# Packed loads, smaller GpSimd pieces, new roots for the norms, hand-placed tables and a new step order in a two-block AdaLN kernel

**Trace summary.** One profiled execution on the slowest core, in us unless ns is written; L12 is line 12 of the kernel. 1 busy time (PEld: TensorE's weight loads), 2 busy tenths in 40 slices (PEclk: granted clock), 3 DMA queues, 4 the chain that ended last, 5 costly groups with the idle time before them and its releaser, 6 DMA issues. The chain is left out here.

```text
span 216.4 us, 3500 instructions; the slowest of 8 cores (206.5 to 216.4 us)
## 1 busy us (share of the span) xinstructions
PE 177.7 (82%) x1221; PEld 139.5 (64%) x1221; DVE 139.8 (65%) x409; ACT 104.0 (48%) x200; POOL 67.0 (31%) x61
## 2 busy tenths in 40 slices
...
GB/s 93 247 288 300 348 232 11 0 0 195 3 2 5 0 0 198 2 0 3 1 100 18 365 6 3 0 5 0 2 0 0 3 0 0 0 2 0 3 0 24
DMA packets 5681, 13.30 MB, mean 61 GB/s; under 512 B 1152, under 2 KB 3104, under 8 KB 5280
## 3 DMA queue, kind: packets, MB, share of 16 engines
...
...
## 5 line engine op out<-in xcount | busy, mean ns | idle before, releaser
L964 DVE TENSOR_REDUCE mx<-bank 128x1 f32<-128x384 f32 (+3 forms) x44 | 25.9, 634 | 9.2 <-PE bank L1205 9.1
L752 ACT ACTIVATE PT<-bank 128x512 f32<-128x512 f32 x40 | 21.0, 601 | 13.4 <-PE bank L1227 13.4
L1141 PE MATMUL bank<-silu_c,wmod 128*128 128x1 f32 x96 | 14.5, 281 | 9.9 <-DMA wmod<-in_wmod 9.8
L1141 PEld LDWEIGHTS bank<-silu_c,wmod 128*128 128x128 f32 x96 | 14.8, 241 | 10.6 <-DMA wmod<-in_wmod 10.1
L1129 PE MATMUL bank<-h_hi,gua_hi 128*128 128x256 f32 x64 | 18.8, 294 | 1.5 <-issue 1.5
L1374 PE MATMUL bank<-ident_b 128*128 128x512 bf16 x55 | 17.1, 437 | 3.4 <-DVE att L992 1.2
L1130 PE MATMUL bank<-h_lo,gua_hi 128*128 128x256 f32 x64 | 18.1, 283 | 0.0
L1131 PE MATMUL bank<-h_hi,gua_lo 128*128 128x256 f32 x64 | 18.1, 282 | 0.0
L764 ACT ACTIVATE sg<-bank 128x256 f32<-128x256 f32 x20 | 7.5, 384 | 18.4 <-PE bank L1131 12.7
L606 POOL TENSOR_SCALAR_AFFINE_SELECT PT<-PT 128x512 f32<-128x512 f32 (+1 forms) x12 | 9.8, 822 | 19.2 <-ACT PT L752 19.1
L1201 PE MATMUL bank<-QKT 64*128 64x128 f32 (+3 forms) x64 | 12.5, 441 | 2.6 <-DVE mx L964 2.3
...
## 6 DMA issues: line engine op xcount, KB each, us to landing
...
```

What stands on the lines that cost most here:

```text
L752: last = a.activation(PT[:, slot, s], ps("st", b, g, u, s)[:], ACT.Exp)
L964: last = v.tensor_reduce(mx[:, group(b, g), t, 2 * i + s:2 * (i + n) - 1 + s:2], ps("mx", b, g, u, s)[:, 0:n * w].rearrange("p (j k) -> p ...
L1141: last = mm(ps("mod_mm", l, half, part)[:, j:j + 1], wmod_s[l][:, c, o:o + P], silu_c[:, l, c:c + 1], start=c == 0, stop=c == DC - 1)
```

**Old kernel.**

| what | value |
|---|---|
| time, median of 2 | 216.6 us (215.5 to 217.7) |
| profiled execution: its time, span of its slowest core | 218.19 us, 216.4 us |
| spans of the 8 cores | 206.5 to 216.4 us |
| mean granted TensorE clock of the cores | 0.913 to 0.967 |
| busy on the slowest core: PE, DVE, ACT, POOL | 177.7, 139.8, 104.0, 67.0 us |
| PE busy, clock, 0 to 20 us | 7.17 us, 1.00 |
| PE busy, clock, 20 to 40 us | 19.91 us, 0.83 |
| PE busy, clock, 40 to 60 us | 19.69 us, 0.74 |
| PE and DVE busy, clock, 180 to 200 us | 12.94 us, 16.95 us, 0.83 |
| ACT_TABLE_LOAD | 13 of 1.28 us |
| warm matmuls (L1374) | 55, 17.1 us |

**Task.**

```python
mod = (silu(L0_c) @ L0_wmod).reshape(2, 6, 1, 256)      # sa, ca, ga, sb, cb, gb; |ga|, |gb| at least 0.25
h = layernorm(x) * (1 + ca) + sa
x = x + ga * attention(h)          # 16 heads of 16; q, k RMS-normed, times gamma, rotary; causal softmax
h = layernorm(x) * (1 + cb) + sb
x = x + gb * (sparsify_2to4(silu(h @ w_gate) * (h @ w_up)) @ w_down)
# second block, own mod:
h = layernorm(x) * (1 + ca) + sa
x = x + ga * ssm(h)                # projection, causal conv of 4 taps, silu, dt = softplus, scan, gate, projection
h = layernorm(x) * (1 + cb) + sb
x = x + gb * (fwht(silu(h @ W1.T) * (h @ W3.T)) @ W2.T)
# rms: q * rsqrt(mean(q*q) + 1e-6); layernorm: (x - mean) / sqrt(var + 1e-5)
```

**Modification.**

- Inputs are packed: `head` (identity, c, first half of x) comes first, `wmodT`, `wqkv` in two parts, `consts` with all small arrays, then `x1` and the other modulation weights in blocks.
- The first modulation (step `mod_out 0 0 0`) is a multiply-and-sum on VectorE with transposed weights, in place of 16 TensorE matmuls.
- The root of the layer norm is a power of -0.5 on GpSimd (`ln_root`), and `ln_stats` is cut in two around it. `ln_T`, `ln_out` and `ln_lo` are cut into the two column chunks c.
- The root of the query and key norms starts from exp(-0.5 ln(x)) on ScalarE, with one Newton round behind it.
- GpSimd's long operations are issued as several of 512 columns.
- Two table sets are loaded by hand, where the set changes in ScalarE's order: 11 places in the new PLAN.
- Warm matmuls read a tile of ones and their places are new (54 in all); the last ones stand ahead of `ln_T 3 1 0`, where 3 stood between it and `gu_mm 3 1 0`.
- PLAN has a new order throughout.

```diff
+            load("head", first[:, 0:H_END + TPH * D], head)
+            load("wmodT", wmodT_s[:], wmodT)
+            for c in range(DC):
+                load(f"wqkv{c}", wq_raw[:, c], wqkv[:, c])
+            load("consts", cst[:], consts)
+            load("x1", first[:, H_END + TPH * D:], x1)
+            load("wmod0", wmod0_s[:, 0], wmod0[:, 0])
+            load("wmod1", wmod0_s[:, 1:4], wmod0[:, 1:4])
...
+            def ln_root(n, b):
+                pool.wait_ge(*done("ln_stats", n, b))
+                w, i = len(tiles_of(n, b)), nth[("ln_stats", n, b)] % 2
+                g.tensor_tensor(ln_rs[:, i, 0:w], ln_ve[:, i, 0:w], ln_half[:, 0:w], ALU.pow).then_inc(sig["ln_root"], 1)
...
+            def silu_T():
+                pe.wait_ge(*done("silu_c"))
+                claim(pe, "silu_T")
+                for c in range(DC):
+                    last = tr(ps("silu_T")[:, P * c:P * c + P], silu_c[:, 0, c:c + 1].broadcast_to([P, P]), ident)
...
             def mod_out(l, k, part):
+                if (l, k, part) == (0, 0, 0):
+                    dve.wait_ge(*done("silu_row"))
+                    dve.wait_ge(came["wmodT"], 16)
+                    for w in range(2):
+                        for c in range(DC):
+                            last = v.tensor_tensor_reduce(wmodT_s[:, w, c], wmodT_s[:, w, c], silu_row, 1.0, float(w), ALU.mult, ALU.add, modT[:, 0, w, c:c + 1])
...
-            def rsqrt(y, x, t):
-                link(v.tensor_scalar(y.bitcast(I32), x.bitcast(I32), -0.5, RSQRT_GUESS, ALU.mult, ALU.add))
-                for _ in range(3):
-                    link(v.tensor_tensor(t, y, y, ALU.mult))
-                    link(v.scalar_tensor_tensor(t, t, -0.5, x, ALU.mult, ALU.mult))
-                    link(v.scalar_tensor_tensor(y, t, 1.5, y, ALU.add, ALU.mult))
...
-                rsqrt(ln_rs[:, 0:w], ln_ve[:, 0:w], nt[:, 0:w])
-                for i, t in enumerate(ts):
-                    last = v.tensor_scalar(xn[:, b, t % TPH], X[:, t], mv[:, i, 0:1], ln_rs[:, i:i + 1], ALU.subtract, ALU.mult)
-                last.then_inc(sig["ln_stats"], 1)
+                v.tensor_scalar(ln_ve[:, i, 0:w], mv[:, i, 0:w, 1], LN_EPS, None, ALU.add).then_inc(sig["ln_stats"], 1)
+            def ln_norm(n, b):
+                dve.wait_ge(*done("ln_root", n, b))
...
+                for j, t in enumerate(tiles_of(n, b)):
+                    last = v.tensor_scalar(xn[:, b, t % TPH], X[:, t], mv[:, i, j, 0:1], ln_rs[:, i, j:j + 1], ALU.subtract, ALU.mult)
...
+            def rms_exp(b):
+                tables_of(SET_LOG)
+                act.wait_ge(*done("rms_mean", b))
+                y = rms_of(qk_rs, b)
+                link(a.activation(y, rms_of(qk_ss, b), ACT.Ln))
+                a.activation(y, y, ACT.Exp, scale=-0.5).then_inc(sig["rms_exp"], 1)
...
-                g.tensor_tensor(lo, whole, hi.bitcast(F32), ALU.subtract).then_inc(split_low, 1)
+                for o in range(0, 4 * D, 2 * D):
+                    cols = slice(o, o + 2 * D)
+                    last = g.tensor_tensor(lo[:, cols], whole[:, cols], hi[:, cols].bitcast(F32), ALU.subtract)
+                last.then_inc(split_low, 1)
...
+            def tables_of(which):
+                if held[0] != which:
+                    held[0] = which
+                    a.preload_act_table_set(which)
...
             def qkv_mm(t):
-                pe.wait_ge(*done("ln_lo", 0, t // TPH))
-                pe.wait_ge(*done("wq_low"))
...
                     for c in range(DC):
+                        if u == "qk":
+                            pe.wait_ge(*done("ln_lo", 0, t // TPH, c))
+                        pe.wait_ge(*done("wq_low" if u == "qk" else "wq_rest", c))
...
-scan 1 1; drive 1 2; had_out 3; gated 0; ln_out 3 1; gated 1; down_mm 2 1 1; scan 1 2; drive 1 3; gated 2; scan 1 3;
-warm 9; gated 3; ln_T 3 1; residual 2 1; ln_stats 3 1; warm 5; hidden 3 1 0; gu_mm 3 1 0; silu 3 1 0; gu_mm 3 1 1;
...
+down_mm 2 1 1; decay 0 2; dt_exp 1; gated 0; gated 1; decay 0 3; warm 11; ln_T 3 1 0; scan 1 2; scan 1 3; gated 2;
+gated 3; residual 2 1; dt_ln 1; ln_T 3 1 1; gu_mm 3 1 0; gu_mm 3 1 1; ln_stats 3 1; widen_act 1; ln_norm 3 1; had_out
```

More of the change, by code:

```diff
@@ L61 @@
 LN_EPS, RMS_EPS = 1e-5, 1e-6
-RSQRT_GUESS = float(0x5F3759DF)
 NEG = -1.0e30
-C_ID = 0
-C_HAD = C_ID + P
+H_ID = 0
+H_C = H_ID + P
+H_END = H_C + 4
+C_HAD = 0
 C_TRI = C_HAD + P
@@ L73 @@
 C_PADROW = C_KEEP + TILES
-C_END = C_PADROW + 2 * TILES
+C_GAM = C_PADROW + 2 * TILES
+C_CHAN = C_GAM + 2 * HD
 S_CONV, S_BIAS, S_ALOG, S_B, S_C, S_D, S_END = 0, 4, 5, 6, 7, 8, 9
+C_DTW = C_CHAN + KC * S_END
+C_DTB = C_DTW + KC * SH
+C_END = C_DTB + SH
 def score_units(b):
@@ L94, in prob_slot @@
     return u if b else len(score_units(0)) * g + u
[L97 to L109, removed]
@@ L133, in heads_end @@
[L133 to L149, removed]
@@ L152, in last_feed @@
[L152 to L164, removed]
@@ L167, in step_sizes @@
[L167 to L186, removed]
@@ L202 @@
[L202 to L211, removed]
@@ new lines @@
+1; qk_low 0; heads_out 0 0; heads_out 0 1; heads_out 0 2; heads_T 0 0; heads_out 0 4; heads_T 0 1; heads_T 0 2;
+heads_T 0 4; heads_T 0 5; heads_out 0 5; rms_exp 1; mod_out 1 1 0; qk_low 1; mod_out 1 0 1; mod_out 0 0 1; mod_out 0 1
+0; rms_cos 2; rms_cos 3; rms_mean 1; rope 2; rope 3; scale_out 1; rms_root 1; rms_scale 2; rms_scale 3; mod_mm 1 0 0;
+heads_out 0 3; heads_out 0 6; split 0 0; heads_T 0 6; heads_T 0 3; warm 0; causal 0 0 0; rowmax 0 0 0; max_mm 0 0 0;
+causal 0 0 1; heads_T 0 7; max_mm 0 0 1; max_mm 0 0 2; causal 0 0 2; warm 1; mod_mm 0 1 1; mod_out 1 0 0; max_mm 0 1
@@ new lines @@
+att_T 1; down_mm 0 1 0; down_mm 1 0 1; ln_T 1 1 0; ln_stats 1 1; ln_T 1 1 1; ln_norm 1 1; residual 1 0; gu_mm 1 1 0;
+gu_mm 1 1 1; gu_mm 1 1 2; gu_mm 1 1 3; neg_a; ln_T 2 0 0; ln_T 2 0 1; att_out 1; gu_mm 1 1 4; ln_out 1 1 0; ln_out 1 1
+1; ln_lo 1 1 0; ln_lo 1 1 1; silu 1 1 0; ln_root 1 1; gu_mm 1 1 5; gu_mm 1 1 6; gu_mm 1 1 7; warm 4; ln_stats 2 0;
+silu 1 1 1; had_mm 0; proj_mm 0 0; down_mm 1 1 0; proj_mm 0 1; hidden 1 1 0; hidden 1 1 1; hidden 1 1 2; proj_mm 0 2;
+ln_norm 2 0; proj_mm 0 3; warm 5; silu 1 1 2; hidden 1 1 3; silu 1 1 3; sparsify 1 0 0; hidden 1 1 4; had_mm 1;
@@ new lines @@
+sparsify 1 0 1; absolute 1 0; hidden 1 1 5; sparsify 1 0 2; warm 6; hidden 1 1 6; sparsify 1 0 3; silu 1 1 4; hidden 1
+1 7; silu 1 1 5; silu 1 1 6; silu 1 1 7; ln_out 2 0 0; ln_out 2 0 1; ln_lo 2 0 0; down_mm 1 1 1; ln_lo 2 0 1; absolute
+1 1; sparsify 1 1 0; sparsify 1 1 1; conv_taps 0; had_out 0; had_mm 2; conv_taps 1; warm 7; ln_root 2 0; sparsify 1 1
+2; dt_mm 0; sparsify 1 1 3; residual 1 1; warm 8; ln_T 2 1 0; ln_T 2 1 1; ln_stats 2 1; ln_norm 2 1; dt_bias 0; ln_lo
+2 1 0; conv_taps 2; conv_taps 3; had_out 1; x_silu 0 0; warm 9; x_silu 0 1; x_silu 0 2; x_silu 0 3; scale_out 2;
@@ new lines @@
+proj_mm 1 0; proj_mm 1 1; dt_exp 0; ln_out 2 1 0; ln_out 2 1 1; spread_mm 0 0; ln_lo 2 1 1; dt_sum 0; conv_sum 0;
+widen_dve 0; conv 0; conv 1; proj_mm 1 2; proj_mm 1 3; conv_sum 1; gate_mm; had_out 2; dt_ln 0; skip 0; skip 1;
+conv_first 0; conv_first 1; drive 0 0; widen_act 0; decay 0 0; drive 0 1; conv_sum 2; spread_mm 0 1; decay 0 1;
+conv_first 2; conv_first 3; scan 0 0; warm 10; dt_bias 1; gate_tanh; scan 0 1; dt_sum 1; drive 0 2; dt_mm 1; x_silu 1
+0; widen_dve 1; drive 0 3; had_mm 3; x_silu 1 1; x_silu 1 2; skip 2; skip 3; spread_mm 1 0; scan 0 2; scan 0 3;
@@ L251 @@
+down_mm 3 1 0; residual 3 1;
 """
 WARM = [
[L256 to L262, removed]
-    (('decay', 0, 1), 1),
-    (('silu', 1, 1, 7), 1),
-    (('scan', 1, 3), 6),
-    (('dt_bias', 0), 6),
-    (('heads_out', 1, 3), 1),
-    (('qkv_out', 3), 1),
-    (('rowmax', 1, 1, 0), 3),
-    (('conv_sum', 2), 8),
+    (('rope', 3), 3),
+    (('mod_out', 1, 0, 0), 4),
+    (('heads_out', 1, 7), 7),
+    (('att_out', 0), 4),
+    (('ln_root', 1, 1), 6),
+    (('ln_norm', 2, 0), 2),
+    (('sparsify', 1, 0, 2), 2),
+    (('conv_taps', 1), 4),
+    (('sparsify', 1, 1, 3), 3),
+    (('x_silu', 0, 0), 4),
+    (('conv_first', 2), 5),
+    (('decay', 0, 3), 10),
@@ L343, in at @@
             return t
+        first = at("first", [P, H_END + TILES * D])
         cst = at("cst", [P, C_END])
+        heat = at("heat", [P, P], BF16)
         ident_b = at("ident_b", [P, P], BF16)
@@ L404, in adaln_blocks @@
         (gua_lo,), _ = over(low_area, ("gua_lo", [P, FC, 2, DC, P], R32))
-        (wmod1,), end = over(area, ("wmod1", [P, DC, 6 * D]))
+        (wmod1_s,), end = over(area, ("wmod1_s", [P, 2, 3, DC, D]))
         assert end <= cursor[0]
@@ L415, in adaln_blocks @@
         PT = at("PT", [P, 7, 2, SEQ])
-        (wmod0,), e1 = over(area, ("wmod0", [P, DC, 6 * D]))
+        (wmodT_s, wmod0_s), e1 = over(area, ("wmodT_s", [P, 2, DC, D]), ("wmod0_s", [P, 4, DC, D]))
         (acc, xc, decay, drive, st0, st1, gt, skip, zs, za, ez, lz, dts), e2 = over(
@@ L439, in adaln_blocks @@
         own_state = acc[:, :, 0:P]
```

(121 more changed lines are left out.)

246 lines of the change are left out of this document (118 added, 128 removed).

**Predicted.** No single engine was taken as the bound: TensorE at a reduced clock from 20 to 60 us, opening transfers, late layer norm chains. Gains of 4, 5.5, 1 and 2 us sum to 12.5 us, giving 204 us, range 197 to 212.

**Effect.** Faster: a run takes 8.5% less time than it did.

| | before | after |
|---|---|---|
| time, median | 217.7 us (214.77 to 220.44, 10 runs) | 198.21 us (197.03 to 199.05, 11 runs) |
| ratio after / before | | 0.9152, 95% interval 0.9108 to 0.9196 |
| profiled execution: time, span of its slowest core | 218.19, 216.4 us | 198.76, 197.0 us |
| mean granted TensorE clock of the cores | 0.913 to 0.967 | 0.939 to 0.973 |
| busy PE, DVE, ACT, POOL on the slowest core | 177.7, 139.8, 104.0, 67.0 us | 168.3, 130.0, 102.5, 77.6 us |

A forecast was written before the change was run, and what follows sets the result against it.

The forecast's parts named there:

- Smaller GpSimd pieces and the rest of the order: GpSimd's operations in smaller pieces and the remaining reordering of steps, throughout the kernel: put at zero gain.
- Opening: Start of the kernel: fewer, earlier transfers and modulation off TensorE start the first projection near 13.5 us, 4 us less.
- Layer norm roots: Layer norms: a GpSimd instruction and two hand-overs, about 0.5 us, replace 1.94 us; four on the path, 5.5 us.
- The norm of (2, 1): One of seven layer norms: may gain nothing, its root standing behind all four convolution sums in GpSimd's order.
- Tables: ScalarE table loads: 11 of 1.283 us instead of 13, exponential and logarithm of the step sizes sharing a set; 2 us.
- Tail: Between the last transposes and the feed-forward: three warm matmuls of 1.28 us go, 1 us gained.
- Query and key roots: Query and key norms: gain on VectorE, but pay hand-overs and a table load; nothing in total.
- The other side: From 165 to 200 us: worse order of decays, scans and table changes idles TensorE, its clock falls; 219 us.

**Why the prediction was right in direction and its range, and too small.**

The main cause of the outcome is the order of the steps, with its places of the warm matmuls (whose results nobody reads), which kept TensorE's clock up in the first attention. With every new operation in place but the old order and the old warm places, the kernel took 211.35 us beside 219.03 before, a ratio of 0.9634 (0.9457 to 0.9811), where the full change reaches 0.9152 (0.9108 to 0.9196); the part up to the first residual addition took 83.3 us, against 84.3 before and 75.7 after. With the changed kernel's first 18 warm matmuls left out, that part took 82.0 us, with a clock of 0.57 to 0.83 from 40 to 60 us, against 1.00 on all cores with them; so without them the new order was only 1.3 us ahead of the old one here. And where the low spells were alike, the old kernel was hardly slower: two of its cores, with two short spells only, took 78.5 and 79.7 us for this part, and nine cores with the new order and the same two spells took 77.7 to 79.8. The order of the other steps and the warm matmuls were not told apart beyond that.

That the measured time lies within the range is in part luck. All of the 12.5 us forecast were put down to the new operations and three warm matmuls, and the new operations by themselves gained 8.0 us; the order, put at nothing, gained 10.3 us. The two errors had opposite signs.

- **"Smaller GpSimd pieces and the rest of the order I put at zero."** This is the step that failed. The order, warm matmuls included, was worth 10.3 of the 18.3 us that the medians over the cores show up to the last residual addition. The page before had the hint: a clock of 0.83 and 0.74 from 20 to 60 us, on cores that differed by 10 us in span with the same instructions. The prediction named that reduced clock as a bound and then gave the change no part in it. What the smaller GpSimd pieces did by themselves was not tried; they are among the operations that gained 8.0 us together.
- **Opening, 4 us less, first projection at 13.5 us.** It came at 14.3 to 15.5 us over the cores, from 15.5 to 17.5: 1.5 us by the medians, 2.1 us on the slowest core. The small copy that feeds VectorE's modulation was queued on ScalarE behind a cast that waited for its data until 10.06 us. With the old order, where that copy stood ahead of the casts, the projection started at 12.0 to 14.7 us, and the first residual addition was no earlier than 80.1 us on any core of two such kernels, against 75.7: an early start alone did not pay.
- **Layer norm roots, 1.4 us each, four on the path, 5.5 us.** The mechanism was right and the size of each near: with the Newton rounds put back alone, one root cost 1.1 us in the middle and 1.2 to 1.3 us at the end. The GpSimd power itself takes 0.55 to 0.70 us. What was missed is what a longer chain triggers: on five of eight cores the clock fell behind the middle root, for 3.5 to 3.9 us more, and all seven roots put back cost 14.6 us by the times (212.81 against 198.21, on two chips), where seven times 1.1 to 1.3 us would be 8 to 9; 10.5 us of it lie between the first attention and the state-space branch.
- **The norm of (2, 1), the state-space branch's in half 1, may gain nothing.** Wrong. From the residual addition to the normalisation it went from 5.40 to 2.84 us. Its root stands behind all four convolution sums, but these ended at 151.97 us and the statistics were ready at 152.00, so it waited for nothing. And before, three of the Newton instructions beside these sums took 0.57 to 0.65 us instead of 0.16.
- **Tables, 2 us.** I counted loads of the whole kernel, 11 for 13. In the state-space branch they went from 7 to 3, 5.1 us of ScalarE, as the compiler had put one between each exponential and logarithm; two were added elsewhere. With tables and roots new and the order old, this stage gained 3.4 us. The tables were not tried alone. The Trainium skill (ScalarE: Activation LUTs, section Table sets: the hidden batching unit) says that exponential and logarithm share a set; the trace agrees, with exponential, logarithm and decays at 166 to 172 us after without a load among them.
- **Tail, 1 us for three warm matmuls.** Worth nothing: with three of them still there, the last part took 14.6 us, and 14.7 without. The chain of waits had named them, at 1.28 us at the low clock of that core, but they filled a time in which ScalarE's output had to be waited for anyway. What this part gained on cores at the full clock, 16.0 to 14.7 us, is about the price of the one root in it, which cost 1.2 to 1.3 us when it was put back.
- **Query and key roots, nothing.** This was not tried apart, and stays open.
- **The other side, 219 us by a worse order in the state-space branch.** It did not come: this branch went from 33.7 to 27.1 us. Orders that are worse there exist, though by another way than the one feared: one GpSimd root in front of two convolution sums made it 36.0 us instead of 28.8.

The Trainium skill (TensorE: Matmul & The Clock Gate, section What's actually happening) says that the clock follows how busy the engine has been, and that the moment of a change differs between runs. The traces agree that it is not the instructions alone: in one execution, with the Newton rounds of the middle norm put back, three cores kept the clock behind the root and five did not (1.00 on one core and 0.74 on another from 80 to 100 us).
